# Scores and mixes of a windowed attention as single-head TensorE tiles in two shared PSUM banks

## What was changed

The scores and the mixes of each head of a pair are matmuls of their own, 64 contracted rows by 32 columns of the array, streaming 64 columns instead of 128. The even heads write to one bank, the odd heads to another, and scores take the lower half of the columns of both banks, mixes the upper half. The keys are kept once, with no zeros, and the values too. Since both kinds of result lie in both banks, a mask waits for the last reader of the mixes or of the scores ahead of it, and a mix for the last reader of the scores or mixes ahead of it. The orders of work on TensorE, ScalarE, VectorE and GpSimd are changed, as shown.

```diff
-        k2 = sb("k2", [P, 2, 2, 2, TILES * PAIRS * 2, WINDOW])
+        kT = sb("kT", [P, 2, 2, TILES * PAIRS * 2, WINDOW])
-        v2 = sb("v2", [P, WINDOWS, 2, 2, HALF // 2])
+        v2 = sb("v2", [P, WINDOWS, 2, HALF // 2])
-        score_bank, mix_bank, ffn_bank, stat_bank = (bank(n) for n in ("score", "mix", "ffn", "stats"))
+        attn_banks = ctx.enter_context(nc.psum_tensor("attn", [P, 2, 512], F32))
+        ffn_bank, stat_bank = bank("ffn"), bank("stats")
+        SCORES, MIXES = slice(0, HALF // 2), slice(HALF // 2, HALF)
...
-                    act.wait_ge(k2_zeroed[h], 1)
-                    for par in range(2):
-                        rows = slice(par * DIM_HEAD, (par + 1) * DIM_HEAD)
-                        nc.scalar.activation(
-                            by_window(k2[rows, h, par])[:, t * 2 * PAIRS:(t + 1) * 2 * PAIRS],
-                            turn_bank[0][rows, :].rearrange("p (n o k) -> p n o k", o=2, k=WINDOW),
-                            COPY).then_inc(k2_ready[h], 1)
+                    nc.scalar.activation(by_window(kT[:, h])[:, t * 2 * PAIRS:(t + 1) * 2 * PAIRS],
+                                         turn_bank[0][:, :].rearrange("p (n o k) -> p n o k", o=2, k=WINDOW),
+                                         COPY).then_inc(kT_ready[h], 1)
...
-            def mask(u, h):
+            def attended(u, h, i):
+                if live(u):
+                    pe.wait_ge((shifted, normed)[i - PROBS][h], u + 1)
+
+            def mask(u, h, after):
                 if live(u):
-                    wait_chunk_before(pe, shifted, u, h)
+                    attended(*after)
...
-                    nc.tensor.matmul(score_bank[:, :], ident16[:, :], windows16[:, u % TILES].rearrange("p h j -> p (h j)"),
-                                     start=True, stop=False, skip_group_check=True)
+                    for e in range(2):
+                        nc.tensor.matmul(attn_banks[:, e, SCORES], ident16[:, :],
+                                         windows16[:, u % TILES].rearrange("p h j -> p (h j)"),
+                                         start=True, stop=False, skip_group_check=True)
...
                 for p in range(PAIRS):
-                    for w in range(TWIN):
-                        rows = slice(w * WINDOW, (w + 1) * WINDOW)
-                        last = nc.tensor.matmul(score_bank[rows, p * P:(p + 1) * P], qT[:, h, p, rows],
-                                                window_keys(t, w, h, p),
-                                                start=False, stop=True, skip_group_check=True)
+                    for e in range(2):
+                        for w in range(TWIN):
+                            rows = slice(w * WINDOW, (w + 1) * WINDOW)
+                            last = nc.tensor.matmul(attn_banks[rows, e, p * DIM_HEAD:(p + 1) * DIM_HEAD],
+                                                    qT[head_rows(e), h, p, rows], window_keys(t, w, h, p)[head_rows(e)],
+                                                    start=False, stop=True, skip_group_check=True)
...
-                wait_chunk_before(pe, normed, u, h)
+                attended(*after)
...
                 for p in range(PAIRS):
-                    for w in range(TWIN):
-                        rows = slice(w * WINDOW, (w + 1) * WINDOW)
-                        last = nc.tensor.matmul(mix_bank[rows, p * P:(p + 1) * P], pT[:, h, p, rows],
-                                                v2[:, t * TWIN + w, :, h, p * DIM_HEAD:(p + 1) * DIM_HEAD],
-                                                start=True, stop=True, skip_group_check=True)
+                    at = HALF // 2 + p * DIM_HEAD
+                    for e in range(2):
+                        for w in range(TWIN):
+                            rows = slice(w * WINDOW, (w + 1) * WINDOW)
+                            last = nc.tensor.matmul(attn_banks[rows, e, at:at + DIM_HEAD], pT[head_rows(e), h, p, rows],
+                                                    v2[head_rows(e), t * TWIN + w, h, p * DIM_HEAD:(p + 1) * DIM_HEAD],
+                                                    start=True, stop=True, skip_group_check=True)
...
             for s in range(UNITS + 2):
+                if s == 2:
+                    first_turn()
+                turn_probs(s - 2, 0, (s - 3, 1, MIXED))
                 score(s - 2, 1)
                 project(s - 1, 0, Q, (s - 2, 1, V))
...
-                mix(s - 2, 0)
-                if s > 1:
-                    mask(s - 1, 0)
+                mix(s - 2, 0, (s - 2, 1, PROBS))
                 turn_probs(s - 2, 1, (s - 2, 0, PROBS))
                 project(s - 1, 1, K, (s - 1, 0, K))
-                mix(s - 2, 1)
+                mix(s - 2, 1, (s - 2, 0, MIXED))
...
-                turn_keys(s - 1, 0, (s - 2, 1, K))
+                turn_keys(s - 1, 0, (s - 2, 1, Q))
                 variance(s - 2)
                 project(s - 1, 1, V, (s - 1, 1, Q))
                 spread_root(s - 2)
+                if s > 1:
+                    mask(s - 1, 0, (s - 2, 1, MIXED))
                 turn_queries(s - 1, 0, (s - 1, 0, K))
...
-                    mask(0, 0)
+                    mask(0, 0, (-1, 1, MIXED))
                 score(s - 1, 0)
                 narrow(s - 2, 0)
-                turn_queries(s - 1, 1, (s - 1, 0, Q))
+                turn_keys(s - 1, 1, (s - 1, 0, Q))
                 narrow(s - 2, 1)
                 narrow(s - 2, 2)
-                mask(s - 1, 1)
-                turn_keys(s - 1, 1, (s - 1, 1, Q))
+                mask(s - 1, 1, (s - 1, 0, PROBS))
+                turn_queries(s - 1, 1, (s - 1, 1, K))
                 project(s, 0, K, (s - 1, 0, V))
-                if s == 1:
-                    first_turn()
-                turn_probs(s - 1, 0, (s - 2, 1, MIXED))
```

More of the change, by code:

```diff
@@ L40 @@
 CROSSES = 2
-V2_POOL, V2_ACT = 3, 2
 GUESS = float(0x5F3759DF)
@@ L121, in layers_kernel @@
         windows = sb("windows", [P, TILES, 2 * WINDOW])
-        windows16 = sb("windows16", [P, TILES, CHEADS, 2 * WINDOW], BF16)
+        windows16 = sb("windows16", [P, TILES, PAIRS, 2 * WINDOW], BF16)
         blocks = sb("blocks", [P, P])
@@ L184, in layers_kernel @@
         turn_bank = [bank("turn0"), bank("turn1")]
-        score_bank, mix_bank, ffn_bank, stat_bank = (bank(n) for n in ("score", "mix", "ffn", "stats"))
+        attn_banks = ctx.enter_context(nc.psum_tensor("attn", [P, 2, 512], F32))
+        ffn_bank, stat_bank = bank("ffn"), bank("stats")
+        SCORES, MIXES = slice(0, HALF // 2), slice(HALF // 2, HALF)
         STAT = slice(NF * P, (NF + 1) * P)
         VALUES = (NF + 1) * P - NF * (P + 1)
-        first_bank, first_var = (stat_bank, mix_bank), (ffn_bank, score_bank)
+        first_bank, first_var = (stat_bank, attn_banks[:, 0]), (ffn_bank, attn_banks[:, 1])
         def sems(names):
@@ L198, in layers_kernel @@
             "loaded_x loaded_centring loaded_ident loaded_windows loaded_vectors loaded_rotary loaded_scales loaded_first")
-        mean_set, zeroed, v2_zeroed, v2_rest_zeroed, copied16 = sems(
-            "mean_set zeroed v2_zeroed v2_rest_zeroed copied16")
-        k2_zeroed, = pairs("k2_zeroed")
+        mean_set, zeroed, v2_zeroed, copied16 = sems("mean_set zeroed v2_zeroed copied16")
         loaded_wqkv0 = sems("loaded_wk0 loaded_wq0 loaded_wv0")
@@ L223, in layers_kernel @@
         v_crossed, = sems("v_crossed")
-        k_turned, q_turned, k2_ready, qT_ready = pairs("k_turned q_turned k2_ready qT_ready")
+        k_turned, q_turned, kT_ready, qT_ready = pairs("k_turned q_turned kT_ready qT_ready")
         scored, peak_done, shifted, probs_ready = pairs("scored peak_done shifted probs_ready")
@@ L265, in window_keys, with head_rows, of_bank, bank_order @@
             even, odd = sorted((at(own), at(other)))
-            return k2[:, h].rearrange("p e o n k -> p e (o n) k")[:, :, even:odd + 1:odd - even]
+            return kT[:, h].rearrange("p o n k -> p (o n) k")[:, even:odd + 1:odd - even]
+        def head_rows(e):
+            return slice(e * DIM_HEAD, (e + 1) * DIM_HEAD)
+        def of_bank(ap):
+            return ap.rearrange("q e (p d) -> q e p d", d=DIM_HEAD)
+        def bank_order(ap):
+            return ap.rearrange("q (p e d) -> q e p d", e=2, d=DIM_HEAD)
         def by_tile(ap):
@@ L330, in move @@
                 for par in range(2):
-                    to = par * 2 * WINDOW + w % 2 * WINDOW
+                    to = par * DIM_HEAD + w % 2 * WINDOW
                     values = vn[w * WINDOW:(w + 1) * WINDOW, t, par:par + 1].rearrange("k o h c -> k o (h c)")
-                    sp.dma_start(v2[to:to + WINDOW, first:first + n, par].rearrange("k s h c -> k s (h c)"),
+                    sp.dma_start(v2[to:to + WINDOW, first:first + n].rearrange("k s h c -> k s (h c)"),
                                  values.broadcast_to([WINDOW, n, HALF])).then_inc(done, 16)
@@ L352, in _ @@
                     at_least(sp, mixed[h], u - TILES + 1)
```

(92 more changed lines are left out.)

2 lines of the change are left out of this document (removed).

## The computation

```python
def local_attention(q, k, v):          # b, 16 heads, 256 tokens, 64 channels
    w = WINDOW                         # 32
    bq, bk, bv = (a.reshape(b, h, n // w, w, d) for a in (q, k, v))
    def look(t):                       # the window before, and the own one
        p = jnp.pad(t, ((0, 0), (0, 0), (1, 0), (0, 0), (0, 0)))
        return jnp.concatenate([p[:, :, :nw], p[:, :, 1:]], axis=3)
    bk2, bv2 = look(bk), look(bv)
    sim = jnp.einsum('bhwie,bhwje->bhwij', bq, bk2) * QK_SCALE
    sim = jnp.where(mask, -jnp.finfo(sim.dtype).max, sim)
    attn = jax.nn.softmax(sim, -1)
    return jnp.einsum('bhwij,bhwje->bhwie', attn, bv2)

for i in range(6):
    x = attn_layer(shift_tokens(x), Wqkv[i], q_scale[i], k_scale[i], Wo[i]) + x
    x = ffn_layer(shift_tokens(x), ln_g[i], ln_b[i], W1[i], b1[i], W2[i], b2[i]) + x
```

## The kernel as it stood

| what | value |
|---|---|
| time, median of 3 runs | 286.57 us (285.64 to 287.72) |
| the profiled execution: its time, its span | 285.39 us, 283.5 us |
| spans of the 8 cores | 280.9 to 283.5 us |
| TensorE (PE) busy | 245.3 us, 87% |
| VectorE (DVE) busy | 216.6 us, 76% |
| ScalarE (ACT) busy | 194.5 us, 69% |
| GpSimd (POOL) busy | 163.8 us, 58% |

### One profiled run, no edit

How to read it: one execution, slowest core, us unless ns; L and a number is a source line. 1 busy time by engine, 2 the same in 40 slices (tenths; PEclk the granted TensorE clock), 3 DMA queues, 4 the chain that set the end, 5 groups by cost and what they waited for, 6 DMA issues and landing times. The chain is left out here.

```text
span 283.5 us, 7475 instructions; the slowest of 8 cores (280.9 to 283.5 us)
## 1 busy us (share of the span) xinstructions
PE 245.3 (87%) x2575; PEld 172.7 (61%) x2598; DVE 216.6 (76%) x562; ACT 194.5 (69%) x355; POOL 163.8 (58%) x182
## 2 busy tenths in 40 slices
PE   3669896999899899899899899899999989997664
PEld 2235563757767666676667567566566567666453
DVE  3478893698798797897897897897897886888513
ACT  4046858759758858768769768769678678588333
POOL 8367464467467558558558468467467466475000
PEclk9968998999999999999999999999999999999995
DMA  5961570691600793501892402853305505105000
GB/s 134 233 185 36 128 224 0 149 295 61 142 12 2 167 255 101 136 2 36 205 246 65 109 0 60 251 197 78 74 2 118 165 3 120 30 3 138 6 0 9
DMA packets 14293, 29.62 MB, mean 104 GB/s; under 512 B 2864, under 2 KB 5040, under 8 KB 14256
## 3 DMA queue, kind: packets, MB, share of 16 engines
q1 hardware_dynamic: 13392, 28.65, 39.1%
q10 hardware_dynamic: 864, 0.49, 0.6%
HBM read 17.20 MB, written 0.13 MB: 61 GB/s over the span
## 5 line engine op out<-in xcount | busy, mean ns | idle before, releaser
L933 PE MATMUL proj<-wqkv,x_attn 128*128 128x512 f32 x144 | 80.7, 645 | 8.9 <-ACT sq L486 4.3
L410 POOL TENSOR_TENSOR rcos<-rcos,rsin 128x512 f32<-128x512 f32 x24 | 30.4, 1269 | 34.3 <-DVE rcos L689 34.3
L486 ACT ACTIVATE sq<-proj 128x512 f32<-128x512 f32 x48 | 28.6, 597 | 29.1 <-PE proj L933 13.8
L916 PE MATMUL turn<-ident,qkr 128*128 128x128 f32 x192 | 30.2, 280 | 9.0 <-POOL qkr L417 6.7
L433 POOL TENSOR_TENSOR rcos<-rcos,rsin 128x512 f32<-128x512 f32 x24 | 30.5, 1270 | 10.9 <-DVE rcos L689 10.9
L426 POOL TENSOR_TENSOR rsin<-q_raw,tables 128x512 f32<-128x512 f32 x24 | 30.5, 1270 | 9.5 <-ACT q_raw L493 9.5
L417 POOL TENSOR_TENSOR qkr<-rcos,rnorm 128x512 f32<-128x512 f32 x24 | 25.0, 1042 | 17.9 <-issue 15.8
L675 DVE TENSOR_REDUCE ssum<-sq 128x16 f32<-128x1024 f32 x24 | 29.3, 1220 | 4.9 <-ACT sq L486 4.6
L689 DVE TENSOR_TENSOR rcos<-proj,tables 128x512 f32<-128x512 f32 x48 | 32.7, 681 | 0.4 <-ACT q_raw L493 0.4
L933 PEld LDWEIGHTS proj<-wqkv,x_attn 128*128 128x128 f32 x144 | 22.5, 197 | 16.8 <-issue 15.1
L516 ACT ACTIVATE k<-turn 64x512 f32<-64x512 f32 x48 | 28.3, 590 | 5.8 <-PE turn L916 5.2
(11 more groups left out here) (111 smaller groups left out, 444.1 us busy)
## 6 DMA issues: line engine op xcount, KB each, us to landing
v<-vn SPq DMA_DIRECT2D x72, 128.0 KB, 2.4
wqkv<-in_Wqkv_dram SPq DMA_DIRECT2D x11, 768.0 KB, 9.0
wo<-in_Wo_dram SPq DMA_DIRECT2D x6, 512.0 KB, 4.2
v<-vn SPq DMA_DIRECT2D x36, 64.0 KB, 2.0
w<-in_W_dram SPq DMA_DIRECT2D x6, 342.0 KB, 5.2
w<-in_W_dram SPq DMA_DIRECT2D x6, 192.0 KB, 6.7
wqkv<-in_Wqkv_dram SPq DMA_DIRECT2D x3, 256.0 KB, 9.0
rotary<-in_rotary_dram ACTq DMA_DIRECT2D x1, 256.0 KB, 4.3
```

The source lines that it names most:

```text
L410: nc.gpsimd.tensor_tensor(rcos[:, h, K], rcos[:, h, K], rsin[:, h, K], ALU.add).then_inc(k_added[h], 1)
L486: nc.scalar.activation(sq[:, h, i], proj_bank[i][:, :], ACT.Square).then_inc(squared[i][h], 1)
L916: return nc.tensor.transpose(out, in_, ident[:, :])
L933: nc.tensor.matmul(proj_bank[h if i == V else i][:, :], x_attn[:, tokens(u)], wqkv[:, layer(u) % 2, h, i], start=True, stop=True).then_inc ...
```

## Measured

New time over old: 1.0338, so slower.

The changed kernel takes 297.24 us (median of 4 runs) against 286.57 us, 3.4% slower: the ratio is 1.0338, with a 95% interval of 1.0229 to 1.0446. Times in this document are medians of all runs of a kernel, while ratios leave out the runs in which one die was slower at a lower clock: one run each of the changed kernel, of the one with its matmuls cut in two and of the one with both remedies, whose medians without it are 296.94, 298.20 and 281.32 us. The profiled execution took 296.94 us. The cores differ more than before: their spans run from 284.7 to 295.0 us, where they ran from 280.9 to 283.5 us, and the metric takes the slowest.

What follows compares the result with a forecast made beforehand. TensorE was taken to bound the steady part, busy 19.22 of a unit's 20.54 us. Saving 0.6 us in each of 12 units, 7 us, plus 0.5 us of zeroing gave 286.6 - 7.5 = 279 us, range 268 to 298 us.

Steps and rivals of the forecast that it cites:

- The way to a slower kernel: Score and mix groups: 64 weight loads one after the other take 1.68 us, 324 us in full; slower by over 1%: 0.34.
- A group of 64 small records takes 0.75 us instead of 1.01: TensorE's four score and mix groups of a unit: each shortens by 0.26 us, 1.0 us less in a unit.
- The mix waits about 0.5 us for the shared bank: First mix of a unit: must follow VectorE's reading of the other half's scores, so it starts about 0.5 us later.
- the other new waits fall behind work in between: Remaining waits from sharing the banks: hidden behind work already in between, so no time was counted for them.
- 0.6 us less in a unit: Steady unit: 1.0 us from groups, 0.5 us bank wait against it, 0.1 us from earlier keys; 7 us in 12 units.
- The zeroing is worth 0.5 us: Zeroing that falls away with the change: worth perhaps 0.5 us over the whole kernel.
- The records and the loads double: TensorE's score and mix groups: 64 records and 64 weight loads each instead of 32, with a group taken at 0.75 us.
- the rival's 37 us: Serial weight loads: 2.7 us more in a unit plus 0.4 us net bank wait, 37 us more; about 300 us if half hides.

## Looking back

### Why the prediction was wrong

The main cause of the slower time is that the change doubled TensorE's instructions in scores and mixes, and these then came late to the engine where the next layers' weights were being loaded. The kernel before with its matmuls merely cut in two, same tiles, banks and orders, went from 286.57 to 298.44 us. With the weight loads of the later layers left out, that kernel took 289.07 us against 287.22 us uncut. The changed kernel gained 12.5 us by the same omission (297.24 to 284.71 us), the kernel before none. TensorE stood still without a releaser for up to 4.5 us at a time, and in the longest of these, on the slowest core, the packet of instructions that ended it came 15.1 us after the one before; without the later loads the same two packets were 8.1 us apart. All 23 such stalls of 0.8 us or more, over the eight cores, ended 1.15 to 1.56 us after a packet of TensorE's instructions had landed. A second cause, 5 to 6 us: the new order of ScalarE copies the second half's values behind the queries. Swapping the two copies alone gave 291.02 us. Both remedies together, the swap and the loads left out, gave 282.10 us.

The measured 297.24 us lies inside the predicted range of 268 to 298 us, which is luck. The way to a slower kernel that the prediction worked out was weight loads that go one after the other, and that did not happen; the two costs that made the kernel slower were in no part of the working.

Point by point:

- **A group of 64 small records takes 0.75 us instead of 1.01.** Nearly right: 0.79 us. Weight loads at 1.68 us a group did not happen. The Trainium skill, in "TensorEngine Tiling (Array Packing)", section "Instruction Overhead", states about 60 cycles of overhead for each matmul. At the full clock of this stretch that is 25 ns, an estimate from the page's figure, and 0.79 us for 32 float32 matmuls of two records each is 24.7 ns: the trace agrees for these tiles, if such a matmul is counted as one. It doesn't for every tile: with 128 rows and the same 64 streamed columns, 32 matmuls took 1.04 us, 32.5 ns each.
- **The mix waits about 0.5 us for the shared bank.** Right where the values came in time: 0.54 to 0.56 us. But the sum said that the other new waits fall behind work in between, and the mask of the second half mostly waited 0.3 to 0.4 us besides (5.0 us in 12 masks). Against it, waits of the old order of work on other engines went away.
- **0.6 us less in a unit.** Nearly right once nothing else is in the way: with both remedies a unit took 20.10 us instead of 20.54, 0.44 us less. In the changed kernel itself the ten middle units took 209.9 us instead of 205.6.
- **The zeroing is worth 0.5 us.** Too small. In the kernel before, ScalarE zeroed value slots for 2.94 us from 41.95 us on, in the first unit, and TensorE waited 2.66 us behind it and the table load that follows. The first unit, from its first score group to that of the second, took 24.7 us, and 20.8 us with both remedies; how much of the 3.9 us is the zeroing and how much the new orders was not tested. In the changed kernel the stall of this unit took back more than that: 30.4 us.
- **The step that failed.** "The records and the loads double" was priced only as the length of a group. Its other price, that an instruction has to be fetched by DMA beside 1.5 MB of weights, was no term of the sum and no rival; the runs put it at 10.0 us in the kernel before with its matmuls cut in two (11.9 us with the later loads, 1.9 us without), and the changed kernel got 12.5 us back with these loads left out. The row that hints at it stood on the page before: a queue of instructions with 21 packets of 16 KB, for about 5200 records of TensorE. The late copy of values, 5 to 6 us, was not in the sum either, though the full diff shows it: the second half's values stand behind the queries in the new order and stood ahead of them in the old.
- **Two slips in the working.** The 1.01 us of a group over its 32 records is 32 ns each, not 26, which is what 0.84 us of weight loads over 32 gives; the sum doesn't use it. And half of the rival's 37 us on top of 286.6 us is 305 us, not 300, beyond the range's upper end of 298 us.

A stall costs more than its length. After the one of 4.52 us the granted clock of the changed kernel was 0.50 for 5 us, the 1.2 GHz level. The kernel before had 1.00 from 39 to 44 us and 0.82 from 44 to 49 us, behind its own wait of 2.66 us. The windows view of the changed kernel:

```profile
core 7: us, PE busy (x) PEld busy (x) DVE busy (x) ACT busy (x) POOL busy (x), PEclk, DMA share, GB/s
39.00:44.00 5.00, 0.49 (x4) 0.36 (x4) 3.29 (x10) 0.26 (x2) 3.30 (x3) 0.92 0.43 163
44.00:49.00 5.00, 5.00 (x18) 3.75 (x18) 0.69 (x1) 2.77 (x5) 0.77 (x1) 0.50 0.01 2
```

In that stretch the 16 records of the output projection took 3.46 us instead of 2.01.

The four groups of a unit became 4 x 0.22 = 0.88 us shorter. TensorE's busy time in a unit seems to fall by less, from 19.22 to 18.84 us with both remedies, but 19.22 us comes from a trace that lacks the records of the masks. On a core of the kernel before that has them it is 19.81 us in a unit of 20.56 us, and the fall is 0.97 us:

```profile
core 3: us, PE busy (x) PEld busy (x) DVE busy (x) ACT busy (x) POOL busy (x), PEclk, DMA share, GB/s
73.19:93.75 20.56, 19.81 (x215) 13.54 (x215) 17.36 (x45) 15.23 (x29) 13.16 (x15) 1.00 0.22 53
```

What stays open: how the loads delay the packets, since the packet that ended a stall took only 0.9 to 1.0 us itself in most cases, and 2.4 us at most. The end, from the last unit's first score group on, took 26.4 us before, 29.2 us in the changed kernel and 29.1 us with both remedies. Its last stretch ran at a lower mean clock, 0.72 and 0.69 against 0.86, with longer waits ahead of the first mix (2.33 and 1.60 us). Which came first wasn't tested. Nor was it tried to keep the loads and feed the instructions in time.

### What to carry to other kernels

Cutting a matmul into smaller tiles has two prices: how closely the records follow each other, and how the instructions get there. Compare the packets of the instruction queue with what the engine executes, and look where large loads meet a stretch of many short instructions; idle time with no releaser, at the same instruction on many cores, which ends a little over 1 us after a packet of that queue has landed, is the mark of it. When an order of work is rewritten for one engine's sake, check for each transfer that a later step needs whether its source is now written later: one swap on an engine that was only 59% busy was worth 5 to 6 us here.

### What the runs showed of the hardware that was not expected

- TensorE's instructions come in packets of 16 KB on a DMA queue of their own: 21 of them before, 33 in the changed kernel and in the kernel before with its matmuls cut in two, for 8316 and 8268 records of TensorE. The other instruction queue had 16 packets in all three. The Trainium skill, in "Runtime: NRT & Kernel Launch", section "Instruction fetch mechanics", states blocks of 16 KiB with 256 instructions, refilled through a DMA queue that the sequencer drives, at a cost that is mostly hidden. Size and queue agree with the trace (0.54 MB in 33 packets). The hiding does not hold here: the kernel with its matmuls cut in two loses 10 us to it, and the measurement decides.
- TensorE ran out of instructions early: from the landing of one packet at 27.6 us to the stall at 39.5 us it ran 223 matmul and 222 weight load records, and then it stood until the next packet was there.
- The delay differs from core to core in one and the same execution: 0.9 to 9.9 us in the mixes of the kernel with its matmuls cut in two. As the slowest core sets the time, it pays for the worst of eight.
- Tiles of 64 rows by 32 columns run 64 float32 records in 0.79 us, tiles of 128 by 32 with the same 64 streamed columns in 1.04 us: two tiles above each other in the array in place of one give a quarter, not a half.
